# A fused token-mixer, attention and expert block on one core: maxima parts, the Cauchy weights and the instruction order rewritten

## Chip, core and metric

One core of a Trainium2 chip runs the whole program in one launch. Its engines are TensorE (PE), VectorE (DVE), ScalarE (ACT), GpSimd (POOL) and the queue that starts transfers (SP); each works its own list of instructions in order and waits on semaphores that the others raise. The metric is device time in microseconds (us), the median of several runs.

## What is computed

The input holds 64 samples ("batches" in the kernel) of 256 tokens by 256 features. For each there are three parts, each with a layer norm and a residual:

```
q, k, v = projections of x per head;  ek = exp(k);  ew = exp(w_bias * mask)
y = sigmoid(q) * (ew @ (ek*v)) / (ew @ ek);  h = layernorm(y @ out_w + x)      # token mixer
S = Q K^T / 4                                                                  # 16 heads of 16
W_tau = softmax(S);  W_sigma = 1/((1 + |S|/beta)^2 + t^2), rows normalised
h = h + x1 + layernorm((0.5*W_tau@V + 0.5*W_sigma@V) @ Wo)                     # x1 = layernorm(h)
top-2 of 8 experts, capacity slots, gelu(x @ w_gate) @ w_down, weighted sum    # experts
```

beta and t are one number per head. The two weightings W_tau and W_sigma are called the two kinds.

## The kernel before

The program has two stages. The tower does mixer, attention and routing for all 64 batches; the expert stage after it gathers the routed rows and multiplies them. The change lies in the tower alone.

The tower is a software pipeline. `step(i)` exists once for each engine and interleaves, in an order written out by hand, pieces of several batches: A is batch i+3 (mixer), B is i+2, X is i+1, M is i (attention scores), C is i-1 and D is i-2. Twelve steps and the last few are unrolled; between them runs a loop of six trips of 8 steps (`turns`). Once in 8 steps the router's block work runs (`choose`, `count`, `gate`, `place`), and every step of the loop sends one batch's four scatter transfers from POOL.

Pieces that the prediction follows:

- Scores. A head's products go through PE twice, `raw_scores` (into `raw_ps`, for the Cauchy kind) and `shifted_scores` (into `sh_ps`, for softmax, with the row maximum already taken off inside the product). Ahead of both, `max_scores` makes each head's scores in the bank `b_ps` and DVE's `head_max` takes the row maxima, 16 turns between PE and DVE for each batch, since the bank is single.
- Maxima. When the 16 are there, `max_parts` (DVE) splits the negated maxima into three bf16 parts, `max_transposed` (PE) turns them, `maxrow_copy` (ACT) copies them and three transfers put them under the query stack. While DVE splits them, `keep_busy` has PE make eight products into `b_ps` that nobody reads.
- Cauchy weights of a pair of heads. DVE's `magnitudes` gives z = |raw|; POOL's `polynomial` does the odd head in two instructions, ACT squares the even head; then ACT takes a logarithm of each half and one exponential with scale -1 for both.
- Mixer. PE's `mix_out` ends the mixer; DVE's `stats` and ACT's `rsqrt` give the norm, DVE's `normalise` writes `hn`, and POOL goes on with `mixer_norm` (tiles `hg`, `h`), later `residual` (tiles `hx`, `hxr`).
- Query and key split. DVE's `part_high`, POOL's `remainder` (tile `qkr`), DVE's `part_mid`, POOL's `part_low` make three bf16 parts of q and k (`qkp`), each waiting for the one before.
- `norm_quad` (DVE) divides a group of four heads' results by their sums (`ntv`) and adds the two kinds (`f_n`). `attention_norm` (POOL) scales and adds the attention's output.

Of the kernel before, what the change touches and what calls it, by code (L numbers as in the profile page):

```python
# [12 lines left out]
ALU = mybir.AluOpType  # L13
# [5 lines left out]
I32 = mybir.dt.int32  # L19
# [15 lines left out]
FILL = 8  # L35
# [170 lines left out]
def tower(nc, g):  # L206
# [10 lines left out]
    with ctx:  # L217
# [25 lines left out]
        b8 = sb("b8", [P, nh])  # L243
        b4 = sb("b4", [P, nh])
        c16t = sb("c16t", [P, nh])
        c16 = sb("c16", [P, nh])
# [38 lines left out]
        nmx = sb("nmx", [P, nh, 2])  # L285
# [56 lines left out]
        with nc.Block() as block:  # L342
# [45 lines left out]
            def _(dve):  # L388
                fills = [(zero_f, 0.0), (ones_b[:, :], 1.0), (eps[:, :], EPS), (filled[:, :, :], 0.0)]
# [16 lines left out]
                dve.tensor_scalar(b8[:, :], beta_sb[:, :], 8.0, None, ALU.mult).then_inc(s_d, 1)  # L406
                dve.tensor_scalar(b4[:, :], beta_sb[:, :], 4.0, None, ALU.mult).then_inc(s_d, 1)
                dve.wait_ge(s_d, 11)
                dve.tensor_tensor(c16t[:, :], b4[:, :], t_sb[:, :], ALU.mult).then_inc(s_d, 1)
                dve.tensor_tensor(c16[:, :], b4[:, :], b4[:, :], ALU.mult).then_inc(s_d, 1)  # L410
                dve.wait_ge(s_d, 13)
                dve.tensor_tensor(c16t[:, :], c16t[:, :], c16t[:, :], ALU.mult).then_inc(s_d, 1)
                dve.wait_ge(s_d, 14)
                dve.tensor_tensor(c16[:, :], c16[:, :], c16t[:, :], ALU.add).then_inc(s_d, 1)
# [11 lines left out]
            mx_full mx_ready nm_neg nm_h nm_r nm_m nm_r2 mparts_ready mt_full mt_ready  # L426
# [18 lines left out]
        with nc.Block() as block:  # L445
            @block.sync
            def _(sp):
# [41 lines left out]
                def step(i, nb):  # L489
                    if has(i + -1, nb):  # L490
                        store_x2(i + -1)
                    if has(i + 4, nb) and i.c + 4 >= 2:
                        load_x(i + 4)
                    if has(i + 2, nb):
                        load_stacks(i + 2)
                    if has(i + 1, nb):
                        load_maxrow(i + 1)
                    if has(i + 3, nb):
                        store_qk(i + 3)
                    if has(i + -1, nb):  # L500
                        store_h2(i + -1)
# [9 lines left out]
            def _(pe):  # L511
# [214 lines left out]
                def step(i, nb):  # L726
# [7 lines left out]
                    on(C, -1, shifted_scores, 3)  # L734
                    on(B, 2, den, 0)
                    on(M, 0, max_scores, 8)
                    on(B, 2, den, 1)
                    on(C, -1, raw_scores, 6)
                    on(C, -1, shifted_scores, 4)
                    on(C, -1, weighted, 1, 0)  # L740
                    on(M, 0, max_scores, 9)
                    on(C, -1, weighted, 1, 1)
                    on(B, 2, num, 0)
                    on(C, -1, shifted_scores, 5)
                    on(M, 0, max_scores, 10)
                    on(B, 2, num, 1)
                    on(C, -1, raw_scores, 7)
                    on(C, -1, weighted_transposed, 1)
                    on(B, 2, mix_out, 0)
                    on(M, 0, max_scores, 11)  # L750
                    on(C, -1, shifted_scores, 6)
                    on(B, 2, mix_out, 1)
                    on(D, -2, x2_transposed)
                    on(M, 0, max_scores, 12)
                    on(C, -1, shifted_scores, 7)
                    on(M, 0, raw_scores, 0)
# [12 lines left out]
                    if counted:
                        positions(counted, i + -2 if D else None)  # L770
                    on(C, -1, weighted, 3, 0)
                    on(B, 2, x1_transposed)
                    on(C, -1, weighted, 3, 1)
                    on(M, 0, shifted_scores, 0)
                    on(B, 2, project, 0, counted)
                    on(M, 0, raw_scores, 2)
                    on(X, 1, max_scores, 0)
                    on(C, -1, weighted_transposed, 3)
                    on(M, 0, shifted_scores, 1)
                    on(B, 2, project, 1)  # L780
# [10 lines left out]
                    on(X, 1, max_scores, 4)
                    on(M, 0, weighted, 0, 1)
                    on(X, 1, max_scores, 5)
                    on(M, 0, shifted_scores, 2)
                    on(M, 0, raw_scores, 5)
                    on(X, 1, max_scores, 6)
                    on(A, 3, q_tok)
                    on(M, 0, weighted_transposed, 0)
                    on(X, 1, max_scores, 7)
# [4 lines left out]
            def _(act):  # L804
# [59 lines left out]
                def cauchy_weights(n, pair):  # L864
# [12 lines left out]
                    need(act, s["l_ready"], n.before(16, 2 * pair + 2))  # L877
# [17 lines left out]
                def step(i, nb):  # L895
# [8 lines left out]
                    on(B, 2, reciprocal)  # L904
                    on(C, -1, weighted_copy, 1)
                    on(C, -1, softmax_weights, 5)
                    on(D, -2, rsqrt, 3, "x2_ready", 2)
                    on(C, -1, cauchy_weights, 5)
                    on(C, -1, softmax_weights, 6)
                    if D:  # L910
                        copy_out(i + -2, t_ps, x2_t, "x2t_full", "x2t_ready", (("lg_full", 0),))
                    on(B, 2, rsqrt, 0, "hn_ready", 2)
                    on(C, -1, cauchy_weights, 6)
                    on(C, -1, weighted_copy, 2)
                    on(C, -1, softmax_weights, 7)
                    on(C, -1, cauchy_weights, 7)
                    on(M, 0, maxrow_copy)
# [813 lines left out]
```

## Time and profile before

| what | us |
|---|---|
| median of 3 runs (4884.31 to 4902.54) | 4896.12 |
| the profiled execution | 4902.86 |
| its span, first to last instruction | 4901.1 |

| engine | busy, us | share of the span |
|---|---|---|
| PE | 4476.3 | 91% |
| DVE | 3386.5 | 69% |
| POOL | 3005.0 | 61% |
| ACT | 2951.4 | 60% |

The table is over both stages, which have different limits; PE's busy time is modelled. A timeline row gives start, duration, engine, line and operation, output<-input, and in brackets how long the engine sat idle before it and for whom.

### The profile page before, as it was taken

What the parts mean: (1) busy time and instruction counts of PE and PEld (TensorE: products, weight loads), DVE (VectorE), ACT (ScalarE), POOL (GpSimd) and SP (SyncE); (2) the same over time, 40 slices, a digit from 0 to 9 for tenths busy, and PEclk for the clock granted to TensorE, in tenths of its full rate; (3) what the DMA queues carried; (4) which work ended last, traced back from release to release, by engine and by line L of the source; (5) the groups of instructions that cost most, each with busy time, mean ns of one, the idle gap of its engine ahead of it and who ended that gap; (6) DMA issues with size and microseconds to landing.
All of it is one profiled execution on the core that took longest, in us unless ns stands there. A gap on an engine that the chain in (4) does not pass through costs nothing. (4 is left out here: it accounts for less than half of the span.)

```text
span 4901.1 us, 101268 instructions
## 1 busy us (share of the span) xinstructions
PE 4476.3 (91%) x33408; PEld 3411.3 (70%) x33408; DVE 3386.5 (69%) x6503; ACT 2951.4 (60%) x4762; POOL 3005.0 (61%) x2508
## 2 busy tenths in 40 slices
PE   4999999989999998998998999864999999999998
PEld 3666666656666666665666666534999999999997
DVE  3787788878787887887887788752555555555554
ACT  1788888878887887887887788861222222222221
POOL 1566667767766776776776676754555555555553
PEclk9999999999999999999999999976999999999999
DMA  3332323322323232332323232302233233232222
GB/s 94 63 77 56 78 64 69 74 59 54 79 56 73 57 79 54 71 62 54 79 57 75 54 76 56 74 17 78 45 63 62 44 62 62 45 62 44 46 46 33
DMA packets 185692, 300.84 MB, mean 61 GB/s; under 512 B 38180, under 2 KB 158246, under 8 KB 171942
## 3 DMA queue, kind: packets, MB, share of 16 engines
q1 hardware_dynamic: 127910, 228.02, 21.1%
q0 software_dynamic: 57344, 67.41, 8.8%
q8 instruction: 221, 3.62, 0.4%
q14 instruction: 217, 1.78, 0.2%
HBM read 170.80 MB, written 123.21 MB: 60 GB/s over the span
## 5 line engine op out<-in xcount | busy, mean ns | idle before, releaser
L1638 ACT ACTIVATE h_f<-h_ps 128x512 f32<-128x512 f32 x512 | 305.4, 599 | 998.7 <-PE h_ps L1606 981.1
L1290 POOL TENSOR_TENSOR zb<-z_sb,b 128x512 f32<-128x512 f32 x512 | 545.9, 1066 | 540.2 <-DVE z_sb L1037 528.1
L1012 DVE TENSOR_REDUCE rmax<-b_ps 128x2 f32<-128x512 f32 x1024 | 700.5, 684 | 253.9 <-PE b_ps L613 247.8
L1540 POOL DMA_INDIRECT out<-eo,out_id x256 | 430.8, 1683 | 514.0 <-DMA out<-eo,out_id 324.0
L1294 POOL TENSOR_TENSOR u_sb<-zb,z_sb 128x512 f32<-128x512 f32 x512 | 651.5, 1272 | 117.6 <-POOL zb L1290 96.6
L1037 DVE TENSOR_SCALAR z_sb<-raw_ps 128x1024 int32<-128x1024 int32 x512 | 621.7, 1214 | 29.8 <-PE raw_ps L639 29.8
L861 ACT ACTIVATE p_sb<-sh_ps 128x1024 f32<-128x1024 f32 x512 | 521.3, 1018 | 160.6 <-PE sh_ps L639 151.4
L1618 PE MATMUL o_ps<-w_hi,ht_hi 128*128 128x256 f32 x2048 | 581.4, 284 | 0.0
L1618 PE MATMUL o_ps<-w_lo,ht_hi 128*128 128x256 f32 x2048 | 576.7, 282 | 0.0
L1618 PE MATMUL o_ps<-w_hi,ht_lo 128*128 128x256 f32 x2048 | 576.0, 281 | 0.0
L881 ACT ACTIVATE g_sb<-u_sb 128x1024 f32<-128x1024 f32 x512 | 541.2, 1057 | 16.2
L613 PE MATMUL b_ps<-k_stack,q_stack 96*128 96x256 bf16 x2048 | 401.2, 277 | 51.5 <-DVE rmax L1012 32.2
L1682 DVE TENSOR_TENSOR eo<-o_ps,slots 128x512 f32<-128x512 f32 x128 | 88.6, 692 | 467.0 <-PE o_ps L1618 467.0
L1606 PE MATMUL h_ps<-xt_hi,w_hi 128*128 128x512 f32 x1024 | 405.1, 396 | 4.8 <-POOL w_lo L1548 4.8
L1606 PE MATMUL h_ps<-xt_hi,w_lo 128*128 128x512 f32 x1024 | 405.2, 396 | 0.0
L1606 PE MATMUL h_ps<-xt_lo,w_hi 128*128 128x512 f32 x1024 | 404.8, 395 | 0.0
L1618 PEld LDWEIGHTS o_ps<-w_hi,ht_lo 128*128 128x128 f32 x2048 | 385.6, 188 | 0.0
L1618 PEld LDWEIGHTS o_ps<-w_hi,ht_hi 128*128 128x128 f32 x2048 | 385.6, 188 | 0.0
L1618 PEld LDWEIGHTS o_ps<-w_lo,ht_hi 128*128 128x128 f32 x2048 | 385.5, 188 | 0.0
L872 ACT ACTIVATE u_sb<-u_sb,c 128x512 f32<-128x512 f32 x512 | 365.5, 714 | 5.3 <-POOL u_sb L1294 5.3
L639 PE MATMUL sh_ps<-q_stack,k_stack 99*128 99x256 bf16 x2048 | 315.6, 277 | 58.1 <-DMA q_stack<-mrow 22.3
L869 ACT ACTIVATE u_sb<-z_sb,b 128x512 f32<-128x512 f32 x512 | 367.1, 717 | 0.0
(172 smaller groups left out, 10250.0 us busy)
## 6 DMA issues: line engine op xcount, KB each, us to landing
qk_dram<-qkp SPq DMA_DIRECT2D x384, 128.0 KB
q_stack<-qk_dram SPq DMA_DIRECT2D x384, 128.0 KB
k_stack<-qk_dram SPq DMA_DIRECT2D x64, 384.0 KB
xb<-in_x SPq DMA_DIRECT2D x64, 256.0 KB, 3.6
k_stack<-qk_dram SPq DMA_DIRECT2D x64, 256.0 KB
x_dram<-x SPq DMA_DIRECT2D x64, 256.0 KB, 2.6
out<-h SPq DMA_DIRECT2D x64, 256.0 KB, 4.1
w_raw<-in_w_experts SPq DMA_DIRECT2D x8, 2048.0 KB, 8.4
```

The costliest lines, as they stand in the source:

```text
L613: mm = pe.matmul(b_ps[:, lt * 256:lt * 256 + 256], q_stack[b][0:SROWS, slot(h), lt * P:lt * P + P], k_stack[b][0:SROWS, slot(h), :], start ...
L861: act.activation(dst.rearrange("p j m n -> p (j m n)"), sh_ps[:, :, :, :].rearrange("p j m n -> p (j m n)"), ACT.Exp, scale=SC).then_inc(s ...
L869: act.activation(u_sb[b][:, 0, :], z_sb[b][:, 0, :], ACT.Square, bias=b4[:, h:h + 1])\
L872: act.activation(u_sb[b][:, 1, :], u_sb[b][:, 1, :], ACT.Ln, bias=c16[:, h + 1:h + 2])\
L881: act.activation(dst.rearrange("p j m n -> p (j m n)"), u_sb[b][:, :, :].rearrange("p j n -> p (j n)"), ACT.Exp, scale=-1.0).then_inc(s["g ...
L1012: dve.tensor_reduce(rmax[:, slot(h), :], b_ps[:, :].rearrange("p (l m) -> p l m", l=2), AX, ALU.max)\
L1037: dve.tensor_scalar(z_sb[b][:, :, :].rearrange("p j n -> p (j n)").bitcast(I32), raw_ps[:, :, :, :].rearrange("p j m n -> p (j m n)").bitc ...
L1290: pool.tensor_tensor(zb[:, :], z_sb[b][:, 1, :], b8[:, h:h + 1].broadcast_to((P, 512)), ALU.add)\
L1294: pool.tensor_tensor(u_sb[b][:, 1, :], zb[:, :], z_sb[b][:, 1, :], ALU.mult).then_inc(s["u_pool"], 1)
L1540: pool.indirect_dma_start(out=out, out_offset=bass.IndirectOffsetOnAxis(ap=out_id[q.b][:, j:j + 1], axis=0), in_=eo[q.b][:, j, :], in_offs ...
L1606: mm = pe.matmul(h_ps[f % 4][:, :], w[:, piece, col:col + P], v[q.b][:, dk, :], start=(dk == 0 and n == 0), stop=(dk == 1 and n == 2))
L1618: mm = pe.matmul(o_ps[:, j, :], v[q.b][:, f, j * P:j * P + P], w[:, piece, col:col + 256], start=(f == 0 and n == 0), stop=(f == fts - 1 a ...
```

## The change

1. `keep_busy` and its eight products are gone.
2. `max_parts` has four instructions in place of five, and in place of two casts it uses a tensor_scalar and a tensor_reduce over a dimension of one element.
3. `norm_quad` adds the two kinds with a tensor_reduce over the dimension of kinds (one operand) in place of a tensor_tensor (two operands).
4. The Cauchy weight is written as 1/((z*slope + offset)^2 + 1), with slope = 1/(4 beta t) and offset = 1/t; the factor 1/t^2 falls out when the rows are normalised. Both heads then have the same constant 1, and ACT takes one logarithm over both. POOL's first instruction is a tensor_scalar with two operands per partition in place of a tensor_tensor with a broadcast operand.
5. All five step orders are new. A finishes its mixer in the same step, `max_transposed` belongs to X, `project_v` to B, `attention_norm` to C.

```diff
-                def keep_busy(n):
-                    need(pe, s["mx_ready"], n.before(nh, nh))
-                    for k in range(FILL):
-                        pe.matmul(b_ps[:, :], identb[:, :], k_stack[n.par][:, 2 * k:2 * k + 2, :], start=True, stop=True)
...
-                    act.activation(u_sb[b][:, 0, :], z_sb[b][:, 0, :], ACT.Square, bias=b4[:, h:h + 1])\
+                    act.activation(u_sb[b][:, 0, :], z_sb[b][:, 0, :], ACT.Square, scale=slope[:, h:h + 1], bias=offset[:, h:h + 1])\
                         .then_inc(s["sq_ready"], 1)
+                    need(act, s["sq_ready"], n.before(8, pair + 1))
                     need(act, s["u_pool"], n.before(8, pair + 1))
-                    act.activation(u_sb[b][:, 1, :], u_sb[b][:, 1, :], ACT.Ln, bias=c16[:, h + 1:h + 2])\
-                        .then_inc(s["l_ready"], 1)
-                    need(act, s["sq_ready"], n.before(8, pair + 1))
-                    act.activation(u_sb[b][:, 0, :], u_sb[b][:, 0, :], ACT.Ln, bias=c16t[:, h:h + 1])\
-                        .then_inc(s["l_ready"], 1)
...
+                                   ACT.Ln, bias=one[:, 0:1]).then_inc(s["l_ready"], 1)
...
-                    dve.tensor_tensor(f_n[:, :, t * 64:t * 64 + 64], nv[:, :, 0, :], nv[:, :, 1, :], ALU.add)\
+                    dve.tensor_reduce(f_n[:, :, t * 64:t * 64 + 64], ntv[:, :, :, :, :].rearrange("p l k h d -> p l (h d) k"), AX, ALU.add)\
...
-                    pool.tensor_tensor(zb[:, :], z_sb[b][:, 1, :], b8[:, h:h + 1].broadcast_to((P, 512)), ALU.add)\
+                    pool.tensor_scalar(zb[:, :], z_sb[b][:, 1, :], slope[:, h:h + 1], offset[:, h:h + 1], ALU.mult, ALU.add)\
...
-                    pool.tensor_tensor(u_sb[b][:, 1, :], zb[:, :], z_sb[b][:, 1, :], ALU.mult).then_inc(s["u_pool"], 1)
+                    pool.tensor_tensor(u_sb[b][:, 1, :], zb[:, :], zb[:, :], ALU.mult).then_inc(s["u_pool"], 1)
```

The order at three places, from the unrolled steps (lines of the kernel before, then of the changed one).

PE, end of a batch's maxima: L613 is `max_scores`, L621 `keep_busy`, L626 `max_transposed`, L694 `logits`, L601 `project_v`. Before:

```order
L613 MATMUL b_ps<-k_stack,q_stack 128x256 x2
L663 MATMUL pv_ps<-ident,f_sb 128x128 x4
L639 MATMUL raw_ps<-q_stack,k_stack 128x256 x4
L621 MATMUL b_ps<-k_stack,identb 128x512 x8
L626 MATMUL b_ps<-identb,mparts 48x128 x2
L694 MATMUL t_ps<-wg_sb,x_t 128x8 x4
L601 MATMUL b_ps<-wva,x_t 128x256 x4
```

Now, with L611 `max_scores`, L556 and L559 the two halves of `mix_out`, L618 `max_transposed`, L599 `project_v`:

```order
L611 MATMUL b_ps<-k_stack,q_stack 128x256 x2
L556 MATMUL a_ps<-xid,xb 128x64 x4
L559 MATMUL a_ps<-outw_sb,y_t 128x256 x2
L631 MATMUL sh_ps<-q_stack,k_stack 128x256 x4
L618 MATMUL b_ps<-identb,mparts 48x128 x2
L556 MATMUL a_ps<-xid,xb 128x64 x4
L559 MATMUL a_ps<-outw_sb,y_t 128x256 x2
L599 MATMUL b_ps<-wva,x_t 128x256 x4
```

Between the last maxima product and the turn of the maxima there now stand half of `mix_out` and a set of shifted scores.

POOL, from `remainder` (L1278) on: zb and u_sb are a `polynomial`, yw and h are `attention_norm`, qkp is `part_low`, hg is `mixer_norm`. Before:

```order
L1278 TENSOR_TENSOR qkr<-qkf,qkp 128x1024
L1290 TENSOR_TENSOR zb<-z_sb,b 128x512
L1294 TENSOR_TENSOR u_sb<-zb,z_sb 128x512
L1257 TENSOR_TENSOR yw<-yn,row_ln_w 128x512
L1260 TENSOR_TENSOR h_1<-yw,hxr 128x512
L1284 TENSOR_TENSOR qkp<-qkr,qkp 128x1024
L1290 TENSOR_TENSOR zb<-z_sb,b 128x512
```

Now (`remainder` is L1265, `part_low` L1271):

```order
L1265 TENSOR_TENSOR qkr<-qkf,qkp 128x1024
L1271 TENSOR_TENSOR qkp<-qkr,qkp 128x1024
L1277 TENSOR_SCALAR zb<-z_sb,slope,offset 128x512
L1281 TENSOR_TENSOR u_sb<-zb 128x512
```

The polynomial of pair 4 has moved ahead of `remainder`, and `attention_norm` behind the polynomials of pairs 5 to 7. From `mixer_norm` to the end of `remainder` POOL has the same set of instructions in both: `mixer_norm`, four polynomials, the four scatters (in the loop), `residual`, `remainder`.

DVE, around `part_mid` (L999, CAST qkp<-qkr): L1012 is `head_max`, L1060 `y_bias`. Before:

```order
L1012 TENSOR_REDUCE rmax<-b_ps 128x2 [waits mx_full]
L1060 TENSOR_TENSOR yb<-t_ps,row_bo 128x512 [waits y_full]
L1012 TENSOR_REDUCE rmax<-b_ps 128x2 [waits mx_full]
L974 BN_STATS stat<-yb 128x6 [waits yb_ready]
L974 BN_STATS stat<-yb 128x6
L978 BN_AGGR mv<-stat 128x2 [waits st2] x2
L1012 TENSOR_REDUCE rmax<-b_ps 128x2 [waits mx_full]
L999 CAST qkp<-qkr 128x1024 [waits part_r]
```

Now (`head_max` is L1001, `part_mid` L988, `y_bias` L1047):

```order
L1001 TENSOR_REDUCE rmax<-b_ps 128x2 [waits mx_full]
L1025 TENSOR_SCALAR z_sb<-raw_ps 128x1024 [waits u_pool,sq_ready,raw_full]
L1001 TENSOR_REDUCE rmax<-b_ps 128x2 [waits mx_full]
L988 CAST qkp<-qkr 128x1024 [waits part_r]
L1001 TENSOR_REDUCE rmax<-b_ps 128x2 [waits mx_full]
L1033 RECIPROCAL rc<-pv_ps 128x16 [waits nt_ready,tr_full]
L1036 TENSOR_TENSOR ntv<-pv_ps,rc 128x256 [waits fn_ready,rc_ready]
L1042 TENSOR_REDUCE f_n<-ntv 128x2x64 [waits ft_full,nt_ready]
L1001 TENSOR_REDUCE rmax<-b_ps 128x2 [waits mx_full]
L1025 TENSOR_SCALAR z_sb<-raw_ps 128x1024 [waits u_pool,sq_ready,raw_full]
L1047 TENSOR_TENSOR yb<-t_ps,row_bo 128x512 [waits y_full]
```

`part_mid` stood behind the seventh maximum, after `y_bias` and its statistics; it now stands behind the sixth, ahead of them.

## Rows read from the trace of the kernel before

**Rows 1.** Busy us and count of PE, PEld, DVE, ACT, POOL, granted clock, tower's middle.

```profile
140.00:3240.00 3100.00, 2863.15 (x23110) 1972.93 (x23108) 2471.29 (x4852) 2541.24 (x4074) 2112.84 (x1718) 0.96 0.31 65
```

**Rows 2.** The copy of the maxima (ACT, once a batch): all, by tile.

```profile
L854 ACT ACTIVATE mrow<-b_ps x64: 360/377/378, 138.3 to 3237.8; 48x256 bf16<-48x256 bf16 x64
```

**Rows 3.** The same copy in the timeline, at two like places four trips apart.

```profile
1097.36 0.38 ACT L854 ACTIVATE mrow<-b_ps 48x256 bf16<-48x256 bf16 x1 [7.18 <-PE b_ps L626]
...
2699.95 0.38 ACT L854 ACTIVATE mrow<-b_ps 48x256 bf16<-48x256 bf16 x1 [6.97 <-PE b_ps L626]
```

**Rows 4.** PE's timeline in an ordinary step.

```profile
2009.61 1.89 PE L681 MATMUL t_ps<-woa,f_t 128*128 128x256 f32 x8
...
2030.18 0.60 PE L569 MATMUL t_ps<-ident,x 128*128 128x128 f32 x4
...
2036.96 1.90 PE L621 MATMUL b_ps<-k_stack,identb 128*128 128x512 bf16 x8
2040.44 0.27 PE L626 MATMUL b_ps<-identb,mparts 128*48 128x128 bf16 x2 [1.57 <-DVE mparts L1030]
...
2041.55 3.40 PE L601 MATMUL b_ps<-wva,x_t 128*128 128x256 f32 x8
```

**Rows 5.** The granted clock (third column from the end) right after that.

```profile
2042.00:2044.00 2.00, 2.00 (x7) 1.56 (x6) 2.00 (x6) 1.97 (x4) 1.39 (x3) 0.50 0.49 90
```

**Rows 6.** DVE's timeline in the same step.

```profile
2015.40 0.96 DVE L999 CAST qkp<-qkr 128x1024 bf16<-128x1024 f32 x1
...
2033.19 0.99 DVE L985 TENSOR_SCALAR hn<-a_ps,mv,rs 128x256 f32<-128x256 f32 x2
...
2036.94 0.36 DVE L1021 TENSOR_SCALAR nmx<-rmax 128x32 f32<-128x32 f32 x1
```

**Rows 7.** DVE groups by line (busy, mean ns, idle before).

```profile
L1012 DVE TENSOR_REDUCE rmax<-b_ps 128x2 f32<-128x512 f32 x1024 | 700.5, 684 | 253.9 <-PE b_ps L613 247.8 <-issue 3.8
...
L1055 DVE TENSOR_TENSOR f_n<-ntv 128x128 f32<-128x128 f32 x256 | 162.1, 633 | 8.8
```

**Rows 8.** DVE's timeline in the step of the router's block and the loop's turn.

```profile
1044.98 0.18 DVE L1115 CAST payload<-tok_ids 128x32 uint32 x1 [7.45 <-DMA slot_dram<-payload,slot_u]
...
1047.82 0.42 DVE L1158 TENSOR_REDUCE loc<-locb 128x32 f32<-128x256 f32 x1
...
1077.93 0.29 DVE L1055 TENSOR_TENSOR f_n<-ntv 128x128 f32<-128x128 f32 x1
...
1095.29 0.32 DVE L1021 TENSOR_SCALAR nmx<-rmax 128x32 f32<-128x32 f32 x1 [7.56 <-issue]
```

**Rows 9.** POOL's timeline in the ordinary step.

```profile
1999.76 1.27 POOL L1260 TENSOR_TENSOR hx<-h,x 128x512 f32<-128x512 f32 x1
2001.20 1.27 POOL L1257 TENSOR_TENSOR hxr<-hx,row_ln_b 128x512 f32<-128x512 f32 x1 [0.18 <-POOL hx L1260]
...
2011.12 2.15 POOL L1278 TENSOR_TENSOR qkr<-qkf,qkp 128x1024 f32<-128x1024 f32 x1
...
2034.45 1.27 POOL L1257 TENSOR_TENSOR hg<-hn,row_ln_g 128x512 f32<-128x512 f32 x1 [1.94 <-DVE hn L985]
...
2044.81 1.05 POOL L1290 TENSOR_TENSOR zb<-z_sb,b 128x512 f32<-128x512 f32 x1
...
2047.36 1.27 POOL L1260 TENSOR_TENSOR hx<-h,x 128x512 f32<-128x512 f32 x1
```

**Rows 10.** POOL groups by line (busy, mean ns, idle before).

```profile
L1290 POOL TENSOR_TENSOR zb<-z_sb,b 128x512 f32<-128x512 f32 x512 | 545.9, 1066 | 540.2 <-DVE z_sb L1037 528.1 <-POOL u_sb L1294 7.7 <-issue 1.3
L379 POOL MEMSET qkr<- 128x512 int32 x1 | 0.5, 544 | 0.0
L381 POOL TENSOR_SCALAR_AFFINE_SELECT ident<-ident 128x128 f32<-128x128 f32 x1 | 0.3, 292 | 0.2 <-POOL qkr L379 0.2
```

**Rows 11.** ACT's timeline, last two instructions of a pair's Cauchy weights.

```profile
2004.40 0.71 ACT L875 ACTIVATE u_sb<-u_sb,c16t 128x512 f32<-128x512 f32 x1
2005.15 1.06 ACT L881 ACTIVATE g_sb<-u_sb 128x1024 f32<-128x1024 f32 x1
```

More of the change, by code:

```diff
@@ L34 @@
 LOOP_FIRST = 12
-FILL = 8
 PERIOD = 8
@@ L388, in _ @@
             def _(dve):
-                fills = [(zero_f, 0.0), (ones_b[:, :], 1.0), (eps[:, :], EPS), (filled[:, :, :], 0.0)]
+                fills = [(zero_f, 0.0), (ones_b[:, :], 1.0), (eps[:, :], EPS), (one[:, :], 1.0), (filled[:, :, :], 0.0)]
                 fills += [(v[:, :, :, :], 0.0) for v in v_sb]
@@ L732, in on @@
                             what(i + d, *args)
[L734 to L744, printed above, removed]
@@ new lines, in step @@
+                    on(M, 0, weighted, 0, 1)
+                    on(M, 0, shifted_scores, 2)
+                    on(X, 1, max_scores, 3)
+                    on(C, -1, f_transposed, None if B else counted)
+                    on(M, 0, raw_scores, 5)
+                    on(X, 1, max_scores, 4)
+                    on(A, 3, q_tok)
+                    on(X, 1, max_scores, 5)
+                    on(M, 0, shifted_scores, 3)
+                    on(M, 0, raw_scores, 6)
+                    on(X, 1, max_scores, 6)
@@ L789, in step @@
+                    on(M, 0, weighted_transposed, 0)
+                    on(X, 1, max_scores, 7)
                     on(C, -1, y_proj, 0)
                     on(C, -1, y_proj, 1)
[L791 to L798, printed above, removed]
@@ L799, in step @@
-                    on(X, 1, max_scores, 7)
+                    on(A, 3, den, 0)
+                    on(X, 1, max_scores, 8)
+                    on(M, 0, raw_scores, 7)
+                    on(M, 0, weighted, 1, 0)
+                    on(M, 0, shifted_scores, 4)
+                    on(X, 1, max_scores, 9)
+                    on(M, 0, weighted, 1, 1)
+                    on(X, 1, raw_scores, 0)
+                    on(X, 1, max_scores, 10)
+                    on(A, 3, den, 1)
+                    on(M, 0, shifted_scores, 5)
@@ new lines, in step @@
+                    on(X, 1, max_scores, 11)
+                    on(M, 0, weighted_transposed, 1)
+                    on(X, 1, max_scores, 12)
+                    on(A, 3, num, 0)
+                    on(X, 1, max_scores, 13)
+                    on(A, 3, num, 1)
+                    on(M, 0, weighted, 2, 0)
+                    on(X, 1, max_scores, 14)
+                    on(M, 0, shifted_scores, 6)
+                    on(M, 0, weighted, 2, 1)
+                    on(X, 1, max_scores, 15)
@@ L801, in _ @@
+                    on(A, 3, mix_out, 0)
+                    on(M, 0, shifted_scores, 7)
+                    on(X, 1, max_transposed)
+                    on(A, 3, mix_out, 1)
+                    on(B, 2, project_v)
+                    on(M, 0, weighted_transposed, 2)
                 turns(pe, nb, step)
@@ L1208, in step @@
+                    on(X, 1, head_max, 5)
+                    on(B, 2, part_mid)
+                    on(X, 1, head_max, 6)
+                    on(M, 0, norm_quad, 0)
+                    on(X, 1, head_max, 7)
+                    on(M, 0, magnitudes, 6)
                     on(C, -1, y_bias)
-                    on(X, 1, head_max, 5)
+                    on(X, 1, head_max, 8)
+                    on(M, 0, magnitudes, 7)
+                    on(X, 1, head_max, 9)
                     if C:
                         stats(i + -1, 2, lambda lt: yb[:, lt, :], "yb_ready", 1, 1)
-                    on(X, 1, head_max, 6)
@@ L1227, in step @@
-                    on(M, 0, norm_quad, 1)
+                    on(X, 1, head_max, 15)
+                    on(X, 1, max_parts)
+                    on(X, 1, magnitudes, 0)
+                    if A:
+                        stats(i + 3, 0, a_half, "mix_full", 1, 1)
                     if C:
@@ L1317, in step @@
                 def step(i, nb):
-                    A, B, X, M = (has(i + d, nb) for d in (3, 2, 1, 0))
+                    A, B, X, M, C = (has(i + d, nb) for d in (3, 2, 1, 0, -1))
                     ring = i.c % 4
```

208 lines of the change are left out of this document (87 added, 121 removed).

## The prediction

> **What bounds the kernel now.** I read the windows first, to part the stages. The tower's middle runs from 140 to 3240 us of the span; the experts behind it are untouched by the change. In that stretch PE is busy 2863 of 3100 us, ACT 2541, DVE 2471 and POOL 2113 [rows 1]: four engines are loaded at 68 to 92%, so no one of them alone sets the time, and the reader should look for rings of waits from engine to engine.
>
> Then the length of a step. 64 copies of the maxima lie between 138.3 and 3237.8 us [rows 2], 63 steps of 49.2 us on average. Four trips of the loop take 1602.6 us [rows 3], 400.6 each. An ordinary step, from one `residual` to the next on POOL, takes 47.6 us [rows 9]; eight of them make 381, so a trip pays 20 more for the router's block and for the loop's turn. The 15 steps outside the trips take 46.4 each (3099.5 less six trips, over 15).
>
> Then the place of the change in PE's timeline. The eight never-read products take 1.90 us and PE still sits 1.57 us waiting for DVE's last part of the maxima [rows 4]; DVE needs from 2036.94 to 2040.4 for the five small instructions [rows 4, 6]. Right behind, the granted clock falls to 0.50, that is from 2.4 to 1.2 GHz [rows 5], after a stretch in which PE had only the wait and a few small products. `project_v` takes 3.40 us there, where the eight matmuls of `y_proj`, of the same size, take 1.89 [rows 4]: 1.5 us lost. So of an ordinary step 1.9 + 1.57 + 1.5 = 5.0 us are a hole on PE, and without it PE could do a step in 42.6.
>
> **The change part by part.** *Never-read products and the place of the turn.* They go, 1.9 us a step, and between the last maximum and `max_transposed` there now stand half of `mix_out` and a set of shifted scores, real work of more than 2 us, while DVE does the parts. The hole is filled, up to 5.0 us a step for PE. Whether the step gets that much shorter depends on the other engines.
>
> *`max_parts`.* Four instructions for five. The time before was 3.4 us with POOL busy [rows 6]; I take 1.6 for the new four. It now lies beside PE's work, so I count nothing on the path; if it were not covered, its 1.6 us would be PE's wait.
>
> *Kinds added by one operand.* The two-operand add takes 0.29 us at a moment when POOL was only starting transfers [rows 8] and 0.633 on average [rows 7]. The nearest reduction of 256 elements takes 0.42 [rows 8]. Four a step: 0.8 us of DVE saved. The trace thus shows an add that is often held to over twice its own time. The Trainium skill's page "VectorE: DVE Perf Modes", section "The perf-mode tier table", gives tensor_reduce only the 1x mode, which speaks against the swap, since the reduction reads 256 elements where the add wrote 128; by that alone the swap would lose 0.13 us each, 0.5 a step, and the trace's mean says otherwise. DVE is not the engine that ends the ring below, so neither changes the sum.
>
> *One logarithm.* Two of 0.71 us become one of 1024 elements, priced like the exponential beside it, 1.06 [rows 11]. But the square was finished behind the other head's logarithm, and now its result is waited for. I take 0.15 us saved a pair, 1.2 a step on ACT, and nothing on the path, since ACT's 2541 us over 63 steps are 40.3 a step, under the step below. If ACT had to hold the step, that is its floor.
>
> *POOL's tensor_scalar.* No row shows one. Each pair's first instruction takes 1.066 us now [rows 10]. One input and two per-partition operands: from below the memset of as many elements, 0.54; from above the row before, or more if the two operands cost something (that is a rival). The only one-input arithmetic on POOL, an affine_select, needs 0.29 for 128 elements [rows 10]. I take 0.65, nearer to that row's kind, 0.42 less than before. The Trainium skill's "GPSIMD Engine Reference", section "Elementwise — side-by-side cycle accounting", puts simple bodies at 1.03 cycles per element and two-input ones at 2.6; that would be an estimate of 0.44 us and a start-up cost, and by it the ring would be about 0.4 us shorter.
>
> *The new order.* It closes a ring that has slack today. From `mixer_norm` to the end of `remainder` POOL has the same set in both orders: from hg at 2034.45 to hx at 2047.36 are 12.9 us (`mixer_norm`, two polynomials, the scatters), `residual` takes 2.7 (1999.76 to 2002.47), two more polynomials 5.1 (2.55 each, from zb at 2044.81 to hx), `remainder` 2.15 [rows 9]. Sum 22.9. Then DVE's `part_mid` may run. Today it starts at 2015.40, two us after `remainder` ended, and from there to the end of hn, which lets `mixer_norm` start again, are 18.8 us [rows 6, 9]; with 0.3 for the hand-over the ring is 42.0, 5.6 less than the step. In the new order `part_mid` stands ahead of `y_bias` and of the seventh maximum, and DVE works in order. So behind it come: `part_mid` 0.9, a maximum 0.7 [rows 7], 0.1 for the signal, then PE's list from the eighth maxima product to the end of `mix_out`. In the trace the stretch from `y_proj` to behind `mix_out` takes 20.6 us [rows 4]; counted in the orders, the new one has one weighted product more and a set of raw scores, one of shifted scores, one transposition and `q_tok` less, an estimate of 19.5. From there to the end of hn are 4.0 today with two maxima between [rows 4, 6], 2.6 without. With the hand-over 24.1 us. The ring is 22.9 + 24.1 = 47.0 with POOL's old price, and 4 x 0.42 less with the new one: 45.4. While DVE is held at `part_mid`, the seventh maximum is queued behind it, and PE's eighth maxima product waits for that.
>
> So the hole of 5.0 us on PE is closed, and 2.8 us of it come back as a wait before the eighth maximum. An ordinary step takes 45.4.
>
> *The router's block and the loop's turn.* Today DVE waits 7.45 us for old scatters ahead of the gates and 7.56 without a releaser at the loop's turn, both of which reach PE [rows 8]; ACT's copy shows the second as 7.18 and 6.97 [rows 3]. The first gets longer: POOL starts the scatters one polynomial later, and `magnitudes` 3 and the first maximum stand behind the gates (+3). The second moves from `max_parts`, where PE had nothing else, to the statistics of B, where PE has its 2.8 us of slack (some -7). I take 15 for the 20 of a trip, within 10 to 22.
>
> **Sum.** A trip: 8 x 45.4 + 15 = 378, 22.5 less, six trips -135. The 15 other steps: without most of the scatters the ring is 5 us shorter, so PE's 42.6 and a little more hold them, 43.4, -45. Together -180 from the profiled execution's 4902.9, which lies 7 above the median shown: 4723, and I say 4720.
>
> **Rivals.**
> - *The ring does not bind, PE does.* If POOL's new instruction costs 0.54 or less and its list reaches `remainder` sooner than I think (the trace has 3.5 us of waiting in that stretch, which I left out), steps go at 43. A trip is 359: -250 - 45, 4610. For it: PE's hole is the largest loss that the timeline shows. Against it: `part_mid` really stands ahead of work that PE needs.
> - *The hole moves and takes the slow clock along.* PE waits 2.8 us in one piece before the eighth maximum; today 1.57 and a few small products were enough for the fall to 0.50 [rows 4, 5], and what stands behind is then matmuls at half speed, in the ring. With today's 1.5 us, 46.9 a step and 390 a trip: 4795. The Trainium skill's page "TensorE: Matmul & The Clock Gate" states that an idle PE is set to half rate; the trace agrees with the 0.50.
> - *The change does not do what it says.* POOL's price stays at 1.07 and the clock falls too: 48.5 a step, 403 a trip, +14 - 45: 4870 to 4900, no change that can be told.
> - *Slower.* POOL's tensor_scalar with two operands per partition is dearer than the broadcast add. Each us more makes the ring 4 longer. At 1.71 us a step is 49.6, a trip 412, and the total passes 4927; at 2.15, what 1024 elements of a two-input subtraction take [rows 9], it is 51.3, and the total 5005. No row of this kind speaks for it, nor can one exclude it.
>
> **How the numbers follow.** A change under 0.5% (24 us) cannot be told from none here. My forecast with its own range, 4660 to 4795 (prices from 0.54 to 1.0, the trips' extra from 10 to 22), has 42 in 100; PE as the bound 24; the clock's rival 14; no change 11; slower 9. So faster 0.80, same 0.11, slower 0.09. The range reaches down to most of the PE case (4570) and up through the clock's case and half of no change (4875).
>
> **What would show it.** The tensor_scalar near 0.65 us; f_n near 0.42; the parts of the maxima near 1.6 together; PE without a wait ahead of `max_transposed` and `project_v` near 1.9; DVE idle before `part_mid`, released by POOL's qkr, and PE waiting for a maximum behind it; steps of `residual` to `residual` at 45.4. The forecast is wrong if `part_mid` does not wait, if the wait sits elsewhere (ACT's exponential of shifted scores behind a Cauchy weight that waits for POOL would be the first place to look), or if a trip's extra is far from 15.

## The result and the profile after

| | us |
|---|---|
| before, median of 4 runs (4884.31 to 4902.54) | 4893.51 |
| changed, median of 4 runs (4829.08 to 4842.9) | 4836.85 |
| ratio | 0.9884, 95% interval 0.9868 to 0.99 |
| span of the profiled execution, changed | 4841.2 |

The kernel is 1.2% faster; 3.6% was forecast. The time lies in the range as a whole (4570 to 4875), but above 4660 to 4795, the range that the forecast's own case had, and the gain is a third of the one predicted.

The tower's middle, as in [rows 1]. All four engines are still loaded, PE at 2784 of 3100 us.

```profile
140.00:3240.00 3100.00, 2784.02 (x22842) 1969.70 (x22842) 2360.46 (x4873) 2565.80 (x3613) 1901.59 (x1749) 0.94 0.32 65
```

The copy of the maxima on ACT over one trip of the loop, to set beside [rows 3]. The differences are the steps.

```profile
1049.20 0.36 ACT L845 ACTIVATE mrow<-b_ps 48x256 bf16<-48x256 bf16 x1
1103.17 0.36 ACT L845 ACTIVATE mrow<-b_ps 48x256 bf16<-48x256 bf16 x1
1150.47 0.36 ACT L845 ACTIVATE mrow<-b_ps 48x256 bf16<-48x256 bf16 x1
1196.33 0.36 ACT L845 ACTIVATE mrow<-b_ps 48x256 bf16<-48x256 bf16 x1
1241.91 0.36 ACT L845 ACTIVATE mrow<-b_ps 48x256 bf16<-48x256 bf16 x1
1289.73 0.36 ACT L845 ACTIVATE mrow<-b_ps 48x256 bf16<-48x256 bf16 x1
1337.51 0.36 ACT L845 ACTIVATE mrow<-b_ps 48x256 bf16<-48x256 bf16 x1
1386.47 0.36 ACT L845 ACTIVATE mrow<-b_ps 48x256 bf16<-48x256 bf16 x1
1442.22 0.36 ACT L845 ACTIVATE mrow<-b_ps 48x256 bf16<-48x256 bf16 x1
```

Two steps take 45.9 and 45.6, near the 45.4 forecast. Two take 47.8. The step behind the turn takes 54.0 and the one after it 47.3, that with `choose` 49.0, that with the gate 55.8. A trip takes 395.0 on average over four, against 400.6 before and 378 forecast.

Prices by line, 200 to 3200 us (busy, mean ns, idle before), for [rows 7, 10, 11].

```profile
L1277 POOL TENSOR_SCALAR zb<-z_sb,slope,offset 128x512 f32<-128x512 f32 x497 | 397.8, 800 | 503.7 <-DVE z_sb L1025 470.7 <-POOL u_sb L1281 30.9 <-ACT g_sb L870 0.4
L1281 POOL TENSOR_TENSOR u_sb<-zb 128x512 f32<-128x512 f32 x497 | 518.0, 1042 | 120.8 <-POOL zb L1277 110.9 <-issue 0.3 <-ACT g_sb L870 0.2
...
L1042 DVE TENSOR_REDUCE f_n<-ntv 128x128 f32<-128x256 f32 x249 | 105.9, 425 | 9.1
```

PE's timeline in a 45.6 us step, in the 47.8 us step after it, and at the gate and the turn, against [rows 4].

```profile
1221.22 0.61 PE L631 MATMUL sh_ps<-q_stack,k_stack 99*128 99x256 bf16 x4 [1.15 <-ACT p_sb L852]
...
1224.23 0.39 PE L611 MATMUL b_ps<-k_stack,q_stack 96*128 96x256 bf16 x2 [1.31 <-DVE rmax L1001]
1224.46 1.89 PE L673 MATMUL t_ps<-woa,f_t 128*128 128x256 f32 x8
...
1241.43 0.29 PE L618 MATMUL b_ps<-identb,mparts 128*48 128x128 bf16 x2
...
1243.51 1.89 PE L599 MATMUL b_ps<-wva,x_t 128*128 128x256 f32 x8
...
1266.80 0.61 PE L631 MATMUL sh_ps<-q_stack,k_stack 99*128 99x256 bf16 x4 [1.08 <-ACT p_sb L852]
...
1267.77 0.64 PE L611 MATMUL b_ps<-k_stack,q_stack 96*128 96x256 bf16 x2
...
1270.20 3.62 PE L673 MATMUL t_ps<-woa,f_t 128*128 128x256 f32 x8
...
1409.30 1.04 PE L631 MATMUL raw_ps<-q_stack,k_stack 96*128 96x256 bf16 x4 [6.53 <-DVE z_sb L1025]
...
1448.91 1.11 PE L567 MATMUL t_ps<-ident,x 128*128 128x128 f32 x4 [2.88 <-issue]
...
1451.52 1.92 PE L519 MATMUL a_ps<-wkv_sb,xb 65*128 65x128 f32 x8
```

The granted clock behind the wait in the 47.8 us step (third column from the end), against [rows 5].

```profile
1266.00:1268.00 2.00, 1.20 (x10) 1.00 (x11) 0.86 (x2) 2.00 (x4) 2.00 (x2) 0.89 0.00 0
1268.00:1270.00 2.00, 1.46 (x8) 1.00 (x7) 1.52 (x4) 1.97 (x3) 1.00 (x2) 0.50 0.00 0
```

DVE's timeline at `part_mid`, the parts of the maxima, the gate and the turn, against [rows 6, 8].

```profile
1222.88 0.69 DVE L988 CAST qkp<-qkr 128x1024 bf16<-128x1024 f32 x1 [1.67 <-POOL qkr L1265]
...
1384.63 0.24 DVE L1010 TENSOR_SCALAR mparts<-rmax 128x32 bf16<-128x32 f32 x1
...
1385.46 0.30 DVE L1018 TENSOR_TENSOR mparts<-nmr,mparts 128x32 bf16<-128x32 f32 x1
...
1406.20 0.18 DVE L1102 CAST payload<-tok_ids 128x32 uint32 x1 [7.03 <-DMA slot_dram<-payload,slot_u]
...
1450.91 1.22 DVE L1025 TENSOR_SCALAR z_sb<-raw_ps 128x1024 int32<-128x1024 int32 x1 [3.15 <-PE raw_ps L631]
1458.72 0.75 DVE L963 BATCH_NORM_STATS2 stat<-h 128x6 f32<-128x256 f32 x2 [6.58 <-issue]
```

POOL's `mixer_norm` and `remainder` around that 45.6 us step and the 47.8 us step after it, against [rows 9].

```profile
1201.11 1.28 POOL L1244 TENSOR_TENSOR hg<-hn,row_ln_g 128x512 f32<-128x512 f32 x1 [1.97 <-DVE hn L974]
...
1220.72 2.13 POOL L1265 TENSOR_TENSOR qkr<-qkf,qkp 128x1024 f32<-128x1024 f32 x1
...
1246.69 1.28 POOL L1244 TENSOR_TENSOR hg<-hn,row_ln_g 128x512 f32<-128x512 f32 x1 [1.97 <-DVE hn L974]
...
1266.28 2.13 POOL L1265 TENSOR_TENSOR qkr<-qkf,qkp 128x1024 f32<-128x1024 f32 x1
...
1294.50 1.27 POOL L1244 TENSOR_TENSOR hg<-hn,row_ln_g 128x512 f32<-128x512 f32 x1 [1.97 <-DVE hn L974]
```

The old hole is closed: no wait ahead of the turn of the maxima in the steps shown (between 200 and 3200 us PE waits 3.0 us for the parts, 118.2 before), and `project_v` takes 1.89. `part_mid` waits for POOL, and PE behind it for a maximum. In the same stretch PE's waits for the maxima grow from 23.2 to 66.3 us and those for ACT's exponential of the shifted scores from 13.5 to 53.1. New are two things: in 17 of 64 batches `y_proj` runs wholly or mostly at half clock (3.62 for 1.89), and at the turn PE's pause, DVE's wait for PE and DVE's own pause stand one behind the other, with PE at half clock in between.

### The profile page after: what moved, and what is told of

It is laid out like the page before. It is cut to its first block and busy times, and to the rows that moved or that the text cites. A ratio compares the mean times of both kernels' runs of the same rounds, so it can differ in the third digit from the quotient of the medians.

```text
span 4841.2 us, 99749 instructions
## 1 busy us (share of the span) xinstructions
PE 4362.8 (90%) x32896; PEld 3388.3 (70%) x32896; DVE 3246.6 (67%) x6440; ACT 2944.0 (61%) x4250; POOL 2762.1 (57%) x2508
## 5 line engine op out<-in xcount | busy, mean ns | idle before, releaser
L1001 DVE TENSOR_REDUCE rmax<-b_ps 128x2 f32<-128x512 f32 x1024 | 703.4, 687 | 273.4 <-PE b_ps L611 264.0
L1277 POOL TENSOR_SCALAR zb<-z_sb,slope,offset 128x512 f32<-128x512 f32 x512 | 409.4, 800 | 540.3 <-DVE z_sb L1025 506.1
L864 ACT ACTIVATE u_sb<-u_sb,one 128x1024 f32<-128x1024 f32 x512 | 588.2, 1149 | 143.1 <-POOL u_sb L1281 130.3
L1281 POOL TENSOR_TENSOR u_sb<-zb 128x512 f32<-128x512 f32 x512 | 533.6, 1042 | 122.1 <-POOL zb L1277 110.9
L870 ACT ACTIVATE g_sb<-u_sb 128x1024 f32<-128x1024 f32 x512 | 541.3, 1057 | 16.7
L611 PE MATMUL b_ps<-k_stack,q_stack 96*128 96x256 bf16 x2048 | 413.0, 284 | 99.2 <-DVE rmax L1001 74.7
L860 ACT ACTIVATE u_sb<-z_sb,offset,slope 128x512 f32<-128x512 f32 x512 | 414.2, 809 | 2.7 <-DVE z_sb L1025 2.7
L631 PE MATMUL raw_ps<-q_stack,k_stack 96*128 96x256 bf16 x2048 | 329.6, 286 | 81.2 <-DVE z_sb L1025 80.8
```

What stands on the lines that cost most here:

```text
L611: mm = pe.matmul(b_ps[:, lt * 256:lt * 256 + 256], q_stack[b][0:SROWS, slot(h), lt * P:lt * P + P], k_stack[b][0:SROWS, slot(h), :], start ...
L864: act.activation(u_sb[b][:, :, :].rearrange("p j n -> p (j n)"), u_sb[b][:, :, :].rearrange("p j n -> p (j n)"), ACT.Ln, bias=one[:, 0:1]) ...
L870: act.activation(dst.rearrange("p j m n -> p (j m n)"), u_sb[b][:, :, :].rearrange("p j n -> p (j n)"), ACT.Exp, scale=-1.0).then_inc(s["g ...
L1001: dve.tensor_reduce(rmax[:, slot(h), :], b_ps[:, :].rearrange("p (l m) -> p l m", l=2), AX, ALU.max)\
L1277: pool.tensor_scalar(zb[:, :], z_sb[b][:, 1, :], slope[:, h:h + 1], offset[:, h:h + 1], ALU.mult, ALU.add)\
L1281: pool.tensor_tensor(u_sb[b][:, 1, :], zb[:, :], zb[:, :], ALU.mult).then_inc(s["u_pool"], 1)
```

## The experiments

The edits start from the changed kernel unless said. Ratios are to the kernel before on the same chip, in five rounds.

**The new order with the old arithmetic.** The five step orders of the changed kernel, which have no `keep_busy`, all else as before:

```diff
-                    pool.tensor_scalar(zb[:, :], z_sb[b][:, 1, :], slope[:, h:h + 1], offset[:, h:h + 1], ALU.mult, ALU.add)\
+                    pool.tensor_tensor(zb[:, :], z_sb[b][:, 1, :], b8[:, h:h + 1].broadcast_to((P, 512)), ALU.add)\
...
```

> The new order with the old arithmetic (five instructions for the parts of the maxima, a two-operand add of the kinds, two logarithms, POOL's pair as tensor_tensor). Theory (the ring through POOL's remainder and DVE's part_mid sets the ordinary step): POOL's pair costs 2.3 us where the changed kernel's takes 1.84, four pairs stand in the ring, so an ordinary step goes from 45.6 to about 47.5, a trip from 395 to about 410, the total to 4930 to 4965, slower than the kernel before. Rival (PE, its clock and the trip's extras hold the time, not the ring): 4840 to 4865.

4950.44, ratio 1.0141 (1.0125 to 1.0157). The order alone loses, as the ring says. A trip takes 410.9, the number that was expected, but by other parts: the ordinary steps take 49.5 on average where 47.5 was expected (48.2 where `y_proj` keeps the clock; it is at half clock in 32 of 64 batches), and a trip is 8 times that and 15 more, where 8 times 47.5 and 30 were expected. All the old arithmetic is back at once here (the add of the kinds takes 0.971 in this order), so this run does not part POOL's price from the rest. The next one does.

**One instruction of POOL dearer.**

```diff
-                    pool.tensor_scalar(zb[:, :], z_sb[b][:, 1, :], slope[:, h:h + 1], offset[:, h:h + 1], ALU.mult, ALU.add)\
+                    pool.tensor_tensor(zb[:, :], z_sb[b][:, 1, :], slope[:, h:h + 1].broadcast_to((P, 512)), ALU.mult)\
```

> The changed kernel with POOL's first instruction of a pair as a tensor_tensor with one broadcast operand (1.07 us by the kernel before) in place of the tensor_scalar (0.80); it leaves out the offset, so the odd heads' weights are others. Theory (four pairs stand in the ring that sets the ordinary step): +0.27 four times, 1.1 a step, 45.6 to 46.7, a trip +8.6, with the loop's 48 steps and some of the others +50 to 60: 4880 to 4895, level with the kernel before. More if the granted clock falls in more steps. Rival (the ring has slack, the clock and the trips' extras hold the time): 4830 to 4845.

POOL's line in this kernel (as the prices above):

```profile
L1277 POOL TENSOR_TENSOR zb<-z_sb,slope 128x512 f32<-128x512 f32 x490 | 517.0, 1055 | 468.9 <-DVE z_sb L1025 442.0 <-POOL u_sb L1281 20.9
```

4883.27, ratio 0.9997 (0.9988 to 1.0006), a trip 402.4. A quarter of a microsecond a pair takes the whole gain away. Over the 20 ordinary steps of four trips, POOL's stretch from `mixer_norm` to the end of `remainder` grows from 21.8 to 22.5, and a step whose `y_proj` keeps the full clock takes 46.5 where it took 45.1 to 45.9. Beside that the half clock strikes 13 of the 20 steps, where it strikes 11 and 8 in the two profiles of the changed kernel. The ring sets the step, and the clock adds to it.

**The new arithmetic in the old order** (with `keep_busy`; only the five step orders go back):

```diff
+                    on(M, 0, keep_busy)
+                    on(M, 0, max_transposed)
...
```

> The order of the kernel before, with keep_busy, and the new arithmetic alone (parts of the maxima, f_n by one operand, one logarithm, POOL's new pair). Theory (each part is worth what it takes from the path of its own order): the old ring has 5.6 us of slack, so POOL's cheaper pair brings nothing there, but the parts of the maxima shrink from 3.4 to about 1.2 us and PE's wait of 1.57 behind keep_busy goes, some 1.5 a step: 4790 to 4810 on the scale of 4890 for the kernel before; 4700 if the slow clock behind that wait went too. Rival (the arithmetic is hidden in the old order as a whole): 4880 to 4895.

4856.49, ratio 0.9946 (0.9931 to 0.996): between the two. PE's timeline in a step of 51.3 us, and the transfers' issue:

```profile
2359.51 1.85 SPq L477 DMA_DIRECT2D q_stack<-mrow  x3
...
2359.84 1.97 PE L600 MATMUL b_ps<-wva,x_t 128*128 128x256 f32 x8
...
2368.20 1.03 PE L638 MATMUL sh_ps<-q_stack,k_stack 99*128 99x256 bf16 x4 [3.80 <-DMA q_stack<-mrow]
2369.03 3.62 PE L592 MATMUL t_ps<-x_t,wqa 128*128 128x256 f32 x8
```

`project_v` takes more than 2.8 us in 6 of 64 batches (42 in the kernel before), but PE then waits for the copied maxima's transfer: 80.0 us in 46 times between 200 and 3200 us, against 17.8 in 11 in the kernel before. In this step the transfers are issued right behind the copy, 8.7 us ahead of PE's start; PE now gets there sooner, and why they take that long is not shown. The wait for the parts, which was to go, only falls from 118.2 to 65.1 us: they take 2.57 us in the median here, not the 1.2 expected and the 1.14 of the changed kernel. So part of the hole closed, part of it moved, and in this step it took the clock along.

**`part_mid` later.**

```diff
-                    on(B, 2, part_mid)
                     on(X, 1, head_max, 6)
...
                     on(X, 1, head_max, 8)
+                    on(B, 2, part_mid)
```

> The changed kernel with DVE's part_mid moved from behind the maximum 5 to behind the maximum 8, so that the maxima 6 to 8 and PE's y_proj no longer stand behind POOL's remainder. Theory (ring): ordinary steps of 43.3 to 44 like those without scatters, PE's waits for the maxima 6 and 7 gone, and most of the slow clock at y_proj with them; a trip 377 to 383, the total 4735 to 4770. Rival 1 (PE's wait is ACT's and the clock's, not part_mid's): 4820 to 4840. Rival 2 (part_low, first in POOL's list, is now later, and the Cauchy weights and stack loads behind it become the wait): 4840 to 4880.

5167.2, ratio 1.0587 (1.0572 to 1.0602). Rival 2, and by far more than it said. PE's and POOL's timeline:

```profile
1350.91 2.13 POOL L1271 TENSOR_TENSOR qkp<-qkr,qkp 128x1024 bf16<-128x1024 f32 x1 [5.33 <-DVE qkp L988]
...
1356.54 0.61 PE L631 MATMUL raw_ps<-q_stack,k_stack 96*128 96x256 bf16 x4 [4.11 <-DVE z_sb L1025]
```

`y_proj` is back at 1.89 in most batches, but POOL now stands at `part_low` with the polynomials behind it. So the next one puts two of them ahead:

```diff
-                    on(B, 2, part_low)
                     on(M, 0, polynomial, 5)
                     on(M, 0, polynomial, 6)
+                    on(B, 2, part_low)
```

> As the kernel with a late part_mid (behind the maximum 8), and on POOL the polynomials 5 and 6 stand ahead of part_low, so that they no longer wait for part_mid. Theory (in that kernel PE's wait for the maxima 6 and 7 went, but part_low at the head of POOL's list held polynomial 5 for 5.3 us and the ring closed there): with the polynomials ahead, neither holds, ordinary steps take 43.3 to 44.5, a trip 378 to 386, the total 4740 to 4785 (before at 4885). Rival (the Cauchy weights 6 and 7, or the later loads of the stacks, hold the step as well): 4840 or more.

4784.73, ratio 0.9794 (0.978 to 0.9808), a trip 384.6. ACT's copies of the maxima:

```profile
1144.07 0.36 ACT L845 ACTIVATE mrow<-b_ps 48x256 bf16<-48x256 bf16 x1
1188.75 0.36 ACT L845 ACTIVATE mrow<-b_ps 48x256 bf16<-48x256 bf16 x1
1233.37 0.36 ACT L845 ACTIVATE mrow<-b_ps 48x256 bf16<-48x256 bf16 x1
```

The ordinary steps mostly fall to 44.6 where `y_proj` keeps the clock, a little short of what was expected, and to 45.6 on average over four trips (46.8 in the changed kernel); `y_proj` is at half clock in 9 batches. POOL's stretch stays at 21.7, and from there to the next `mixer_norm` it is 22.9 in place of 23.8. The gate's step falls too, from 58.2 to 54.4.

**Work in the wait, to keep the clock.**

```diff
+                    for k in range(4):
+                        pe.matmul(raw_ps[:, 0, :, :], identb[:, :], k_stack[n.par][:, 2 * k:2 * k + 2, :], start=True, stop=True)
...
                     on(M, 0, shifted_scores, 3)
```

> The changed kernel with four products of 128x512 that nobody reads, 0.24 us each, ahead of the shifted scores 3 (into the bank of the raw scores, free there), where PE waits 1.15 us for ACT's exponential and the granted clock then falls in 18 of 63 steps. They are added work. Theory (the fall of the clock costs 1.7 us at y_proj and 2.2 us a step where it strikes): y_proj takes 1.89 in nearly all steps, steps of 47.8 become 45.6, the total falls by 25 to 40 to about 4795. Rival (the clock's loss is hidden in the ring's wait, or the added products delay PE as much): 4825 to 4850.

4849.37, ratio 0.9924 (0.9912 to 0.9936). PE's timeline:

```profile
1236.13 1.04 PE L618 MATMUL raw_ps<-k_stack,identb 128*128 128x512 bf16 x4 [0.74 <-DVE z_sb L1031]
...
1239.27 1.89 PE L678 MATMUL t_ps<-woa,f_t 128*128 128x256 f32 x8
```

Half right: `y_proj` takes 1.89 in every step of the loop, and most ordinary steps become 45.5. The five ordinary steps of a trip take 231.5 in place of 234.1. But the products cost 1.1 us in each of the first ten steps (44.97 for 43.82), 1.2 at `choose` and 0.9 at the turn; a trip takes 394.3, as without. The total is the rival's: the clock's loss is real and no gain is left.

**The gate later.**

```diff
-                    if counted:
-                        gate(counted, counted_last(i, nb), spent)
                     on(M, 0, magnitudes, 3)
...
                     on(X, 1, head_max, 5)
+                    if counted:
+                        gate(counted, counted_last(i, nb), spent)
```

> The changed kernel with the router's gate moved on DVE from ahead of magnitudes 3 to behind the maximum 5, and place behind the maximum 10, 13 to 25 us later in the step, when the old scatters have landed. Theory (the trip's extra that was forecast too low is DVE's wait for old scatters, which holds magnitudes 3): the wait of 7 to 10 us in the gate step goes, a trip falls by 7 to 9 us to about 387, the total by 40 to 55 to about 4790. Rival (the wait only hides other waits of that step, or the small instructions between the maxima cost as much): 4825 to 4845.

4802.76, ratio 0.9834 (0.982 to 0.9848). A trip falls by 7.4, to 387.6, the gate's step from 58.2 to 51.0, as expected. In the total, by the ratio here and the two of the changed kernel (0.9884 above, 0.9904 below), that is 24 to 34 us, less than the 40 to 55 expected.

**The turn.**

```diff
+                    on(M, 0, magnitudes, 1)
                     if B:
                         stats(i + 2, 1, lambda lt: h1[:, lt, :], "h1_ready", 1, 1)
...
-                    on(X, 1, magnitudes, 1)
```

> The changed kernel with DVE's last instruction of a step, magnitudes 1, written as the first of the next step: the same sequence, only the loop's turn stands ahead of it. Theory (at the turn PE's pause of 2.9 us and DVE's of 6.6 us run one behind the other, since magnitudes 1 waits for PE's raw scores behind PE's pause): they now overlap, the step at the turn falls from 54 to about 51, the total by 15 to 20 to about 4819. Rival (DVE's pause begins later for another reason, or PE then waits for DVE all the same): 4830 to 4840.

4826.16, ratio 0.989 (0.9874 to 0.9905): no difference that its rounds can tell, though the step at the turn is 50.3 in place of 54.0. Hence the changed kernel again, beside gate and turn together:

> The changed kernel as it is, beside the three others of this call, so that differences of 15 to 25 us can be told: 0.9884 of the kernel before by its first timing, 0.9868 to 0.99.

4834.91, ratio 0.9904 (0.9886 to 0.9921).

> The changed kernel with the late gate and place, and magnitudes 1 behind the loop's turn, and nothing else. The late gate alone gave 0.9834; magnitudes 1 alone gave 0.989, no difference from the changed kernel, though its step at the turn was 4 us shorter. Theory (the turn's 4 us are real and were lost in the scatter of that run): both add, 0.9834 less 0.004, 0.979 to 0.981. Rival (what the turn gives is taken by the next wait): 0.983 to 0.985.

4786.11, ratio 0.9807 (0.9792 to 0.9822), a trip 384.9. DVE's timeline at the gate and the turn:

```profile
1400.73 0.78 DVE L1102 CAST payload<-tok_ids 128x32 uint32 x1
...
1435.33 1.23 DVE L1025 TENSOR_SCALAR z_sb<-raw_ps 128x1024 int32<-128x1024 int32 x1 [4.56 <-issue]
```

The gate waits for nothing, and of DVE's 3.15 and 6.58 at the turn 4.56 are left. (Two pauses that only overlapped would leave the longer one; why DVE's own is shorter here is not shown.) Together they give 49 us on one chip; the turn's part shows in its step, but in the total its interval still touches that of the gate alone.

**All together, and `choose`.**

> The late part_mid with polynomials 5 and 6 ahead of part_low, the late gate and place, and magnitudes 1 written behind the loop's turn, all in one. Theory: the savings add, since they lie in different steps of a trip or different parts of a step: 10 to 17 a trip from the ring, 4 to 7 from the gate, 3 from the turn, in all 4690 to 4740. Rival (what one frees the next wait takes): no more than the better of the single ones, 4740 to 4785.

4740.5, ratio 0.9709 (0.9696 to 0.9721), the lowest median, on the border between theory and rival; a trip 376.4. ACT's copies at the turn and behind it:

```profile
1419.38 0.36 ACT L845 ACTIVATE mrow<-b_ps 48x256 bf16<-48x256 bf16 x1
1469.15 0.36 ACT L845 ACTIVATE mrow<-b_ps 48x256 bf16<-48x256 bf16 x1
1515.26 0.36 ACT L845 ACTIVATE mrow<-b_ps 48x256 bf16<-48x256 bf16 x1
1559.89 0.36 ACT L845 ACTIVATE mrow<-b_ps 48x256 bf16<-48x256 bf16 x1
```

The savings add, as far as runs on different chips can tell: 0.9904 less 0.0110 for `part_mid` and less 0.0097 for gate and turn would be 0.9697. On top of it:

```diff
-                    if choice:
-                        choose(choice, i + -3)
                     if B:
                         normalise(i + 2, 1, lambda lt: h1[:, lt, :], x1, "x1_ready", ("hx0_ready", "x1t_full"))
+                    if choice:
+                        choose(choice, i + -3)
```

> The combined kernel (late part_mid with polynomials 5 and 6 ahead of part_low, late gate and place, magnitudes 1 behind the turn) and, once in 8 steps, choose behind the normalising of x1 in place of ahead of it, and on ACT the gate's exponential behind the copy of x1. Theory (PE waits 3.9 us for x1 behind choose's 13 small instructions, and the step with choose takes 49.4 where its neighbours take 44.6): PE's wait goes and the step takes 46.5 to 48, 9 to 18 us in all, 4722 to 4732. Rival (the logits and magnitudes 2, which still stand behind choose, hold PE just as long): 4738 to 4745.

4749.62, ratio 0.9725 (0.9712 to 0.9738): the rival, and 5 us above its range. PE's timeline in that step, first in the combined kernel, then in this one:

```profile
1707.73 1.11 PE L567 MATMUL a_ps<-ident,x 128*128 128x128 f32 x4 [3.86 <-DVE x L974]
...
1701.81 0.65 PE L567 MATMUL a_ps<-ident,x 128*128 128x128 f32 x4 [0.18 <-DVE x L974]
...
1706.93 1.03 PE L631 MATMUL raw_ps<-q_stack,k_stack 96*128 96x256 bf16 x4 [4.03 <-DVE z_sb L1025]
```

The wait of 3.9 for x1 became one of 4.03 for magnitudes 2, which is still queued behind `choose`.

## Why the prediction was right in kind and wrong in size

*The ring: right, at full clock.* Forecast 45.4, measured 45.6, made of 21.7 on POOL (`mixer_norm` at 1201.11 to `qkr` done at 1222.85; forecast 22.9 less four times 0.42) and 23.8 from there (24.1). That is a step in which `y_proj` keeps the full clock, 9 of the 20 ordinary steps of four trips. In the others POOL's stretch is the same 21.7 and the rest is longer (26.1 in the 47.8 us step), so the ordinary steps take 46.8 on average. The wait of PE that I put at 2.8 in one piece, before the eighth maximum, is two: 1.31 there and 1.15 for ACT's exponential, the place that I had named as the first to look at. The slope came out with some luck: four times 0.255 us more on POOL should make 8.2 a trip and made 7.4 to 9.0, against the two profiles of the changed kernel (395.0 and 393.4), but POOL's stretch grew by 0.7 a step and not by 1.0, and more steps at half clock made up for it. Freed of `part_mid`, the step falls, by 1.0 to 44.6: the next limit lies there, where I had put it at 42.6.

*Prices.* The tensor_scalar takes 0.80, not 0.65 (0.88 in POOL's stretch of the ring), but the product of zb with itself takes 1.04 where the product of two tensors took 1.27, so a pair saves 0.50 where 0.42 was taken: that POOL's stretch comes out near the forecast is luck. f_n takes 0.425 (0.42). The maxima's parts take 1.13 from 1384.63 to 1385.76 (1.6). At 1077.93, where the add took 0.29, POOL stood idle and was not starting transfers, as I had read it. By the Trainium skill's page "VectorE: DVE Perf Modes", section "The perf-mode tier table", the reduction should lose against the add; the add's mean in this kernel was 0.633 [rows 7], and the measurement decides. The estimate of 0.44 from the "GPSIMD Engine Reference" of the Trainium skill is further from the 0.80 than the row's was; and four times the 0.21 between 0.65 and that estimate is 0.84, not the 0.4 that I wrote, on which nothing hung.

*The step that failed* is "I take 15 for the 20 of a trip, within 10 to 22". A trip takes 8 times 45.6 and 30 more. By place, over four trips: the gate's step 58.2, 12.6 over the ordinary one; the turn's 54.0, 8.4; `choose` 48.8, 3.2; and 6.1 in the other five. So the router's block and the turn, which the term was for, take 24 where 15 was forecast. The gate's wait grew as forecast, by 3.7 (six waits in the loop of the kernel before average 4.3, not the 7.45 that I had taken for typical; six now 8.0). The turn's "some -7" did not come: 20 and 3.7 without it are 24. I moved DVE's stall to where PE has slack and did not ask what DVE waits for first. PE pauses too, 2.2 to 2.9 (3.1 to 3.5 in the kernel before, which I had not counted), and `magnitudes` 1 waits for PE's raw scores before DVE reaches its own pause. Of the 17 us a trip missed, 9 are this term, 6 the half clock in the ordinary steps, and 2 are 8 times the 0.2 of the step. Gate and turn moved, a trip is 384.9: the gate's step takes 50.6 and the turn's 50.0.

*The clock's rival was partly the case.* I gave it 14 in 100 as an alternative to the ring; it came on top of it, in 17 of 64 batches and in 11 of the 20 ordinary steps of four trips, and makes nearly all of the 6.1. Its 46.9 a step is near the 46.8 that the ordinary steps average, but it had 1.5 lost in every step behind PE's wait for the eighth maximum. Here about half of the steps lose about 2.2, and in the step shown the clock falls ahead of that wait, behind the one for ACT's exponential: the maxima products at 1267.77 take 0.64, those at 1224.23 took 0.39. Four products put into ACT's wait kept the clock. What decides in which steps it falls stays open: the two steps shown have the same wait of 1.1.

*The other 15 steps* took 44.7 for 43.4. The first ten, without scatters, take 43.8, as said; those behind them and at the end pay for router blocks and loop like a trip. In all, the 63 steps gave 59 us of the 180: 34 from the trips (135 forecast), 25 from the others (45).

What bounds the 44.6 of the fastest kernel stays open. PE alone it is not: in such a step PE still stands idle for 2.7 us.

## What to carry to other kernels

A term for "what happens once in eight steps" deserves the same list as the ordinary step: for each pause, what the engine waits for before it gets there, and who is queued behind; mean waits, not the first one found. An order that closes one hole is worth what the ring behind it allows: here the order alone lost 1.4%, the arithmetic alone won 0.5%, and both together 1.2%. When a wait is moved off an engine, look at the head of the list of the engine that it waits for: the same `part_mid` three maxima later made the changed kernel 7% slower, and 1% faster once two of POOL's polynomials changed places with `part_low`.

## What was not expected of the hardware

POOL's product of a 128x512 tensor with itself takes 1042 ns, of two tensors 1272. ACT's square with a scale operand beside the bias takes 809 ns, without 717, and one logarithm of 1024 elements 1149 against 1057 for the exponential, so that three instructions of ACT became two and saved only 0.19 us a pair. Both differences are 92 ns, and in both the dearer instruction has one more operand per partition (the square's slope, the logarithm's constant 1); no run tries that by itself. At the loop's turn PE and DVE each pause without a releaser that the trace shows: in the changed kernel 2.2 to 2.9 us on PE and 6.4 to 7.5 on DVE.
